# Moving the last eight section lists of a graph kernel from the sums stage into the score stage

**Profiler page.** How to read it: one execution, slowest core, us unless ns; L and a number is a source line. 1 busy time by engine, 2 the same in 40 slices (tenths; PEclk the granted TensorE clock), 3 DMA queues, 4 the chain that set the end, 5 groups by cost and what they waited for, 6 DMA issues and landing times. The chain is left out here.

```text
span 1562.2 us, 34737 instructions
## 1 busy us (share of the span) xinstructions
PE 1165.1 (75%) x9468; PEld 681.7 (44%) x9469; DVE 1066.9 (68%) x2758; ACT 428.7 (27%) x796; POOL 654.7 (42%) x757
## 2 busy tenths in 40 slices
PE   1999999999999933229999646666666555488995
PEld 0444444444444421115555135555555444343442
DVE  8856756666676653436664559999999878555754
ACT  2624434444344440003332000000111111063420
POOL 2665652666610000023331058878878876101110
PEclk9999999999999955559999855666666655689998
DMA  9844645546456002136663888888888887312322
GB/s 364 262 136 136 190 136 175 176 135 188 130 173 209 0 27 82 22 131 214 216 210 105 247 256 250 256 266 270 274 270 286 271 261 250 83 42 81 107 107 81
DMA packets 142073, 276.45 MB, mean 177 GB/s; under 512 B 29530, under 2 KB 43167, under 8 KB 142028
## 3 DMA queue, kind: packets, MB, share of 16 engines
q1 hardware_dynamic: 103404, 160.77, 31.1%
q0 software_dynamic: 28720, 98.25, 21.4%
q10 hardware_dynamic: 9904, 16.92, 3.5%
HBM read 230.29 MB, written 45.60 MB: 177 GB/s over the span
## 5 line engine op out<-in xcount | busy, mean ns | idle before, releaser
L387 PE MATMUL sums_ps_agg<-xs,sums_adj 128*128 128x512 f16 x1024 | 387.5, 378 | 39.7 <-DVE xs L462 33.5
L1894 PE MATMUL att_ps_out<-att_rows,att_weights 128*64 128x65 f32 x4608 | 271.2, 298 | 178.3 <-ACT att_ps_out L1824 95.7
L388 PE MATMUL sums_ps_agg<-xs,sums_adj 128*128 128x512 f16 x1024 | 387.7, 379 | 0.0
L1802 POOL DMA_INDIRECT att_rows<-row_d,att_idx x288 | 316.4, 1099 | 87.6 <-issue 73.5
L1894 PEld LDWEIGHTS att_ps_out<-att_rows,att_weights 128*64 128x64 f32 x4608 | 239.2, 205 | 211.0 <-DVE att_weights L1863 140.4
L1854 DVE TENSOR_TENSOR att_higher<-att_t_bc,att_rows 128x512 f32<-128x512 f32 x288 | 197.0, 684 | 0.0
L1863 DVE TENSOR_TENSOR att_weights<-att_higher,att_edges 128x512 f32<-128x512 f32 x288 | 193.4, 681 | 0.0
L387 PEld LDWEIGHTS sums_ps_agg<-xs,sums_adj 128*128 128x128 f16 x1024 | 98.8, 96 | 165.4 <-issue 36.0
L390 PE MATMUL sums_ps_deg<-sums_one,sums_adj 128*128 128x1 f16 x1024 | 169.5, 166 | 0.0
L302 ACT ACTIVATE sums_begun<-sums_slot_row,sums_leads 32x128 f16<-32x128 f32 x320 | 100.3, 388 | 210.8 <-PE sums_ps_row L369 165.5
L390 PEld LDWEIGHTS sums_ps_deg<-sums_one,sums_adj 128*128 128x128 f16 x1024 | 98.2, 96 | 122.9 <-issue 1.7
(11 more groups left out here) (356 smaller groups left out, 1390.6 us busy)
## 6 DMA issues: line engine op xcount, KB each, us to landing
sums_adj_in<-in_adj_t_dram SPq DMA_DIRECT2D x64, 1024.0 KB
att_t_bc<-trow_d ACTq DMA_DIRECT2D x64, 256.0 KB
row_d<-row_all SPq DMA_DIRECT2D x8, 1056.0 KB, 7.0
xs<-in_x_dram SPq DMA_DIRECT2D x8, 1024.0 KB, 12.5
rel_d<-sums_zeros SPq DMA_DIRECT2D x8, 1024.0 KB, 8.0
agg_d<-sums_agg SPq DMA_DIRECT2D x8, 1024.0 KB, 5.2
node_parts<-agg_d SPq DMA_DIRECT2D x32, 256.0 KB
node_parts<-in_x_dram SPq DMA_DIRECT2D x32, 256.0 KB
```

What stands on the lines that cost most here:

```text
L387: nc.tensor.matmul(ps_agg[:, i, :], block_t, xs[:, j, 0:F], start=(j == 0), stop=False)
L388: nc.tensor.matmul(ps_agg[:, i, :], block_t, xs[:, j, F:2 * F], start=False, stop=(j == NT - 1))
L1802: gp.indirect_dma_start(rows[:, i, :], None, k.row_d, bass.IndirectOffsetOnAxis(ap=idx[q][:, i - begin:i - begin + 1], axis=0), bounds_che ...
L1894: last = nc.tensor.matmul(ps_out[at:at + DH, (DH + 1) * p:(DH + 1) * (p + 1)], weights[:, i, h, :], rows[:, i, (DH + 1) * h:(DH + 1) * (h ...
```

**Old kernel.**

| what | before |
|---|---|
| time, median of 3 (lowest to highest) | 1562.16 us (1561.18 to 1565.93) |
| the profiled execution: its own time, its span | 1564.76 us, 1562.2 us |
| PE (matmul) busy | 1165.1 us, 75% |
| DVE busy | 1066.9 us, 68% |
| ACT busy | 428.7 us, 27% |
| POOL busy | 654.7 us, 42% |
| mean granted TensorE clock | 0.83 |

**Task.**

```python
def reference(x, adj, rel_pair_index, Wq, bq, Wk, bk, W, a1, a2, W1, b1, ..., W4, b4):
    x = layernorm(x + L0(x, adj, ...))
    x = layernorm(x + L1(x, adj, ...))
    return x

# L0: N, H, E, HEADS = 4096, 512, 10000, 8
q = (x[sub] @ Wq.T + bq).reshape(-1, HEADS, DK)
k = (x[obj] @ Wk.T + bk).reshape(-1, HEADS, DK)
att = ((q * k).sum(-1) / sqrt(DK)).T
scores = zeros((HEADS, n, n)).at[:, sub, obj].set(att)
scores = where(adj == 0, -inf, scores)
scores = scores.at[:, di, di].set(1e-07)
factor = softmax(scores, axis=2).sum(axis=0) / HEADS
return factor @ x

# L1, for each of 8 heads
Wh = x @ W
e = leaky_relu(Wh @ a1 [:, None] + Wh @ a2 [None, :], 0.2)
att = softmax(where(adj > 0, e, -9e15))
h = elu(att @ Wh)          # then four dense layers
```

**Change tried.** The lists of the last group's eight sections (56 to 63) are no longer made in the sums stage, whose last pass ends with section 55. The score stage makes them, spread over its first tile, in an order of their own on each engine. There are now two row buffers of two banks each, the five `begun` tiles come from one ScalarE activation over 640 slots (with a new slot row made by GpSimd and VectorE), the stage's `ps_xs`, `ps_xo`, `ps_q`, `ps_k` share the two banks of `ps_att`, and TensorE awaits the weights ahead of the query product instead of at the start of the stage.

```diff
@@ neighbour_sums
-            second(SECS, False, True, True, True)
+            second(SECS, False, True, True, False)
...
             groups(act, second)
-            for c in range(PIECES, LAG):
-                begin(SECS, c)
...
             groups(pe, second)
-            for c in range(PIECES, LAG):
-                choose(SECS, c)
...
             groups(dve, second)
-            for c in range(PIECES, LAG + 1):
-                count(SECS, c)
@@ relation_scores
-        ps_seg, ps_xs, ps_xo = ps("ps_seg", [P, F]), ps("ps_xs", [P, F]), ps("ps_xo", [P, F])
-        ps_q, ps_k, ps_att = ps("ps_q", [P, F]), ps("ps_k", [P, F]), ps("ps_att", [P, 2, F])
+        ps_seg, ps_att = ps("ps_seg", [P, F]), ps("ps_att", [P, 2, F])
+        ps_xs, ps_xo = ps_att[:, 0, :], ps_att[:, 1, :]
+        ps_q, ps_k = ps_xs, ps_xo
+        ps_row = [ps(f"ps_row{b}", [P, F]) for b in range(4)]
+        begun = sb("begun", [TR, 2, FIX, P], f16)
+        marked, found = sb("marked", [P, 2, FIX, P], f16), sb("found", [P, 2, FIX])
+        slot_i, slot_row = sb("slot_i", [NT, FIX * P], i32), sb("slot_row", [NT, FIX * P])
...
+        LAST = NS - SPS
+        def row_of(i, q):
+            at = q % 3 * (P + 1)
+            return ps_row[2 * (i % 2) + q // 3][:, at:at + P + 1]
@@ vector
+            nc.vector.memset(begun[NT:TR, :, :, :], 1.0)
...
             dve.wait_ge(iotas, 1)
+            nc.vector.tensor_copy(slot_row[:, :], slot_i[:, :]).then_inc(slots_ready, 2)
...
+            def count(i):
+                at = dve.value_load(k.tiles[0:1, 1, LAST + i:LAST + i + 1], min_val=0, max_val=(NS - 1) * QMAX)
+                dve.wait_ge(chosen, i + 1)
+                for q in range(FIX):
+                    last = nc.vector.tensor_scalar(marked[:, i % 2, q, :], row_of(i, q)[:, 0:P], ls.slot[:, q:q + 1], 0.0,
+                                                   ALU.is_le, ALU.add, accum_out=found[:, i % 2, q:q + 1])
+                last.then_inc(hits, 1)
+                dve.wait_ge(hits, i + 1)
+                for b, (lo, hi) in enumerate(((0, 3), (3, FIX))):
+                    bases = ps_row[2 * (i % 2) + b][:, 0:(hi - lo) * (P + 1)].rearrange("p (q f) -> p q f",
+                                                                                        f=P + 1)[:, :, P]
+                    last = nc.vector.tensor_tensor(k.index[:, bass.ds(at + lo, hi - lo)], found[:, i % 2, lo:hi], bases,
+                                                   ALU.add)
+                last.then_inc(counted, 1)
+                dve.wait_ge(counted, i + 1)
...
                 step.then(nc.vector.tensor_scalar(away[:, :], same[:, :], BIG, -BIG, ALU.mult, ALU.add))
+                if first:
+                    for i in range(4):
+                        count(i)
                 dve.wait_ge(q_copied, t + 1)
...
                                         ALU.mult).then_inc(attd_ready, 1)
+                if first:
+                    count(4)
+                    count(5)
                 dve.wait_ge(att_spread, t + 1)
...
                 nc.vector.tensor_copy(got.count[:, :], got.valid[:, :]).then_inc(new_ready, 1)
+                if first:
+                    count(6)
+                    count(7)
@@ tensor
-            pe.wait_ge(w_ld, 64)
+            def choose(i):
+                pe.wait_ge(begun_ready, i + 1)
+                if i >= 2:
+                    pe.wait_ge(counted, i - 1)
+                for q in range(FIX):
+                    last = nc.tensor.matmul(row_of(i, q), begun[:, i % 2, q, :], ls.steps[:, LAST + i, :],
+                                            start=True, stop=True, skip_group_check=True)
+                last.then_inc(chosen, 1)
...
+                if first:
+                    choose(0)
+                    choose(1)
                 pe.wait_ge(diag_ready, t + 1)
                 nc.tensor.matmul(ps_seg[:, 0:P], k.ones[:, :], diag[:, :], start=True,
                                  stop=True).then_inc(seg_ready, 1)
...
                 last.then_inc(turned, 1)
+                if first:
+                    choose(2)
+                    pe.wait_ge(w_ld, 64)
                 pe.wait_ge(turned_sb, 2 * (t + 1))
                 for xt, wt, out, b in ((xt_sub, wq, ps_q, 0), (xt_obj, wk, ps_k, 1)):
+                    if first and b == 1:
+                        choose(3)
...
                 last.then_inc(qk_ready, 1)
+                if first:
+                    choose(4)
+                    choose(5)
                 pe.wait_ge(attd_ready, t + 1)
...
                 last.then_inc(att_spread, 1)
+                if first:
+                    choose(6)
                 pe.wait_ge(terms_ready, t + 1)
...
+                if first:
+                    choose(7)
@@ scalar
+            def begin(i):
+                if i >= 2:
+                    act.wait_ge(chosen, i - 1)
+                nc.scalar.activation(begun[0:NT, i % 2, :, :].rearrange("t q p -> t (q p)"), slot_row[:, :], ACT.Sign,
+                                     bias=ls.lead[:, LAST + i:LAST + i + 1]).then_inc(begun_ready, 1)
...
+                if first:
+                    act.wait_ge(slots_ready, 2)
+                    for i in range(4):
+                        begin(i)
                 act.wait_ge(turned, t + 1)
...
+                if first:
+                    begin(4)
+                    begin(5)
                 act.wait_ge(qk_ready, t + 1)
                 nc.scalar.copy(q_sb[:, :], ps_q[:, :]).then_inc(q_copied, 1)
+                if first:
+                    begin(6)
+                    begin(7)
                 act.wait_ge(drop_ready, t + 1)
@@ gpsimd
+            nc.gpsimd.iota(slot_i[:, :], [[1, FIX * P]], base=0, channel_multiplier=0)
             nc.gpsimd.iota(tile_i[:, :], [[1, TABS]], base=0, channel_multiplier=TABS).then_inc(iotas, 1)
```

More of the change, by code:

```diff
@@ L732, in relation_scores @@
         terms = sb("terms", [P, H + 1])
-        ps_seg, ps_xs, ps_xo = ps("ps_seg", [P, F]), ps("ps_xs", [P, F]), ps("ps_xo", [P, F])
-        ps_q, ps_k, ps_att = ps("ps_q", [P, F]), ps("ps_k", [P, F]), ps("ps_att", [P, 2, F])
+        ps_seg, ps_att = ps("ps_seg", [P, F]), ps("ps_att", [P, 2, F])
[5 more added lines that the diff above has]
+        slot_i, slot_row = sb("slot_i", [NT, FIX * P], i32), sb("slot_row", [NT, FIX * P])
+        slots_ready, begun_ready, chosen = sem("slots_ready"), sem("begun_ready"), sem("chosen")
+        hits, counted = sem("hits"), sem("counted")
+        LAST = NS - SPS
+        def row_of(i, q):
+            at = q % 3 * (P + 1)
+            return ps_row[2 * (i % 2) + q // 3][:, at:at + P + 1]
         w_ld, key_ld, tile_done, gath_ld, new_st = (sem("w_ld"), sem("key_ld"), sem("tile_done"), sem("gath_ld"),
@@ L807, in _ @@
                                            ALU.mult, ALU.add).then_inc(table_ready, 1)
+            def count(i):
[13 more added lines that the diff above has]
+                dve.wait_ge(counted, i + 1)
             n = dve.value_load(k.nlist[0:1, 0:1], min_val=0, max_val=RP * RC)
             def tile(t):
+                first = isinstance(t, int) and t == 0
                 step = Chain(dve, dve_step, t * LINKS)
@@ L904, in _ @@
             n = act.value_load(k.nlist[0:1, 0:1], min_val=0, max_val=RP * RC)
-            def tile(t):
+            def begin(i):
[3 more added lines that the diff above has]
+                                     bias=ls.lead[:, LAST + i:LAST + i + 1]).then_inc(begun_ready, 1)
+            def tile(t):
+                first = isinstance(t, int) and t == 0
+                if first:
+                    act.wait_ge(slots_ready, 2)
+                    for i in range(4):
+                        begin(i)
                 act.wait_ge(turned, t + 1)
```

**Outcome.** Change in run time: -1.3%.

| what | before | after |
|---|---|---|
| time, median (lowest to highest) | 1561.67 us (1561.14 to 1565.93) | 1543.7 us (1542.6 to 1544.82) |
| ratio after to before, 95% interval | | 0.9871 [0.9848, 0.9894] |
| the same in a later series of more runs | 1563.3 us (1559.22 to 1566.71) | 1541.11 us (1537.96 to 1546.19), ratio 0.9865 [0.9844, 0.9886] |
| span of the profiled execution | 1562.2 us | 1543.0 us |
| DVE, PE, ACT busy | 1066.9, 1165.1, 428.7 us | 1070.6, 1169.6, 422.5 us |

The account below looks back on a forecast made before the run. The prediction took a chain between engines, none of them full, to bound the kernel; -22.75 - 3.2 + 0.6 + 0.5 + 0.5 = -24.4 us against 1562.16 gave 1538 us, range 1532 to 1543.

Parts of the forecast that it names:

- the tail of the sums stage: End of the sums stage: eight moved sections, about 2.84 us each with nothing else running, leave it whole, -22.75 us.
- gathers start earlier, since the segment product no longer waits for the weights: Score stage start: 4.9 us of slack, less 1.5 to 2 for VectorE's preparations, starts the gathers earlier, -3.2 us.
- fourth section's products between the query and key products: Score stage, TensorE: the fourth moved section's products stand between the query and key products, +0.6 us.
- two counts behind the spread scores, against a gap of 3.9 us: Score stage, while TensorE spreads the scores: two counts need 4 to 5 us against VectorE's idle 3.9, +0.5 us.
- two counts at the end, beside a scatter of 3.7 us: Score stage end: the last two counts run after the new sums beside the store, 0 to +1, taken as +0.5 us.
- The strongest way to no gain: Score stage: eight sections in series on its path give back 22.7 us, time about 1559; chance of within 0.3%: 0.03.

**Why the prediction had the direction and the mechanism, and 1.5 to 1.7 us too much gain in the score stage.**

The prediction was 1538 us (1532 to 1543), from 1562.16 and a sum of -24.4. The median was 1543.7 us, 0.7 above that range; the ratio 0.9871 on 1562.16 gives 1542.0, and the later series had a median of 1541.1. In the traces the two stages that the change touches became 23.2 us shorter together, and 22.9 in a second pair of executions; the rest of the distance to the times arises in the stages behind them.

**Main cause: the tail of the sums stage.** The lists of the last eight sections were made there one after another, 2.84 us each, with nothing beside them. Without them the score stage starts at 569.21 us instead of 592.51, and in a second pair of executions at 568.83 instead of 591.59: 23.3 and 22.8 us. The prediction had 22.75 for this term.

**The score stage took the same work at no cost in length, but not for free.** It is 50.5 us long before and 50.6 after, while VectorE's busy time in it went from 15.9 to 30.9 us. With only the weight wait moved it took 46.15 us, and with only the lists moved 53.94. So the lists cost 3.4 to 4.4 us there, and the later weight wait pays as much; the stage itself repeats within 0.2 us in a second execution of either kernel. Of the 4.4 us, 1.85 are VectorE's preparations (the input of the segment product begins 8.24 instead of 6.39 us into the stage) and 1.45 the counts at the end. Where TensorE still waits for the weights first, the preparations fall mostly into that wait (the segment product begins only 0.6 us later than before), and the lists cost 3.4 us. Every kernel with the lists in the score stage also has the two row buffers and the one activation for a section; what these are worth by themselves no run shows. The Trainium skill's Perfetto Trace Analysis (Optimization Strategy) says that kernels whose contended engine changes over time can gain by interleaving their regimes. The trace agrees: a chain of 22.8 us went into a stage in which VectorE had been idle for 34.6 of 50.5 us.

**The terms inside that stage, as the prediction put them and as the traces have them** (each point as its distance from the stage's first transfer, after less before; two pairs of executions):

| step | predicted | first pair | second pair |
|---|---|---|---|
| gathers start earlier, since the segment product no longer waits for the weights (read at the first transposes) | -3.2 | -2.8 (19.05 to 16.25) | -3.2 (19.29 to 16.05) |
| fourth section's products between the query and key products (read at the query-key product) | +0.6 | +0.7 | +1.0 |
| two counts behind the spread scores, against a gap of 3.9 us (read at the mask of the scores) | +0.5 | +0.5 | +0.5 |
| between there and the scatter | none | +0.2 | +0.2 |
| two counts at the end, beside a scatter of 3.7 us (read at the next stage) | +0.5 | +1.45 | +1.44 |
| sum | -1.6 | +0.1 | -0.1 |

The first three points in the first pair, before and then after:

```profile
611.56 1.12 PE L879 MATMUL score_ps_xs<-ident,score_x_sub 128*128 128x128 f32 x4 [6.66 <-DMA score_old<-stats_d,score_sub_i]
...
626.88 0.69 DVE L836 TENSOR_TENSOR score_qk<-score_q_sb,score_ps_k 128x512 f32<-128x512 f32 x1 [19.90 <-ACT score_q_sb L910]
...
633.75 1.22 DVE L847 TENSOR_TENSOR score_seg_att<-score_ps_att,score_away 128x1024 f32<-128x1024 f32 x1 [3.87 <-PE score_ps_att L891]
```

```profile
585.46 1.12 PE L927 MATMUL score_ps_att<-ident,score_x_sub 128*128 128x128 f32 x4 [6.87 <-DMA score_old<-stats_d,score_sub_i]
...
601.51 0.69 DVE L866 TENSOR_TENSOR score_qk<-score_q_sb,score_ps_att 128x512 f32<-128x512 f32 x1 [3.50 <-ACT score_q_sb L985]
...
608.89 1.23 DVE L880 TENSOR_TENSOR score_seg_att<-score_ps_att,score_away 128x1024 f32<-128x1024 f32 x1
```

**The step that failed is the gap of the last of these terms.** The prediction set two counts of 2.0 to 2.5 us beside a scatter that it took to last 3.74 us, and allowed 0 to 1 us. The counts had about the predicted size: the two took 618.64 - 613.70 = 4.9 us behind the new sums, with VectorE standing for 0.5 us ahead of the first and 0.7 us between them. The profile puts the 0.5 us down to the last products, but VectorE stood as long (0.51 us) in the kernel with one count there, whose products had ended 5.7 us before. What was too long is the gap. The 3.74 us run from the scatter's start to the start of the next stage, and the next stage does not start at once behind the last instruction either: VectorE wrote the last list until 618.64, and the next stage started 1.1 us later, at 619.78, as in each of the four executions with two counts there. The prediction had no such step behind the counts. By that, some 2.6 of the 3.74 us are the scatter's own, an estimate (3.74 - 1.1), as no row shows its end. The scatter, begun at 614.59, would have let the next stage start at 618.33, 1.45 us earlier. With one count there instead of two the next stage followed the scatter's start by 3.68 us again, instead of 5.19, and the stage took 49.13 us, 1.4 less.

**The rest of the terms** came out within half a us. The fourth section's products themselves cost 0.4 us in both pairs (the key product begins 1.44 instead of 1.05 us behind the start of the query's bias product); most of the remaining 0.3 and 0.6 us is the query product ahead of them, which took 5.9 and 6.1 us at a mean granted clock of 0.61 and 0.58, instead of 5.7 and 5.6 us at 0.64. The prediction had no term for it. The gathers' gain differs by 0.4 us between the pairs and is as sized in the second.

**The strongest way to no gain**, that begin, products and count fall in series on the path and give back 22.7 us, did not happen: at most 4.4 us came back.

**What was left out of the sum: how far executions of one kernel lie apart.** In the first pair of traces the last stage took 5.2 us more after the change (198.56 to 203.75), which looks like a gain given back. Executed once more, the kernel before took 201.96 us there and the kernel after 198.27, so a loss of that size is no property of the change; whether one of a us or two is, the runs do not show. The attention stage scatters likewise, 455.2 to 464.0 us over eight executions with the same work. The stages behind the score stage turn a difference of 23 us into spans that differ by 19.2 us in the one pair and by 24.1 in the other. The prediction's range had 5 us on the slow side, and one stage's scatter alone is larger.

The last stage's differences are those of TensorE's granted clock. Its length less TensorE's busy time is 38.0 to 38.7 us in all seven executions without added products, while the busy time itself goes from 160.0 to 165.2 us for the same instructions. The engine stands 17.0 to 17.8 us idle, resumes at 0.50, and the clock rises at a different point of the same work. First the execution with 203.75 us, then the one with 198.27, in the stretches that lie 5.5 us and more behind the first transpose (granted clock in the last column but two; 0.50 is 1.2 GHz, 1.00 is 2.4):

```profile
1353.70:1355.70 2.00, 2.00 (x4) 0.78 (x3) 2.00 (x2) 1.97 (x2) 0.00 (x0) 0.50 0.01 4
```

```profile
1353.00:1355.00 2.00, 2.00 (x6) 0.92 (x5) 2.00 (x2) 1.97 (x2) 0.00 (x0) 1.00 0.01 4
```

Both have TensorE busy throughout; the one ends four matmuls in 2 us, the other six. The first hidden product takes 9.59 us in the one and 7.11 in the other. Two more places, products that follow an idle time of 4.1 to 5.2 us, differ in the same way: 6.77 and 6.27 us in the one, 5.12 and 5.37 in the other. The three differences sum to 5.0 of the 5.5 us. The Trainium skill's TensorE: Matmul & The Clock Gate (What's actually happening) says that the slow clock is the default, that activity releases it, and that the same kernel shows a different number of slow products from run to run. The traces agree: 9.59 and 7.11 us for the same 16 instructions of the same kernel.

**What to carry to other kernels.**

A chain that runs alone at the end of one stage is worth moving whole into the next if the engines that it needs are idle there: its length comes off in full (22.8 to 23.3 us here), and what comes back is its preparation and what overhangs the gaps, here 3.4 to 4.4 us. Size each gap against the work with the pauses between its parts. At the end of a stage set the end of the work against the end of the transfer, and not against the start of the next stage, which comes some time behind the last instruction (1.1 us behind VectorE here). Before a difference of some us in a far stage is put down to a change, look at that stage in a second execution of both kernels.

**What the runs showed of the hardware that was not expected.**

Six products added ahead of the last stage's transposes raised TensorE's granted clock to 1.00. It was back at 0.50 when the transposes were done, which kept the engine busy for little more than half of the time (1.03 to 1.23 of each 2 us); the 16 instructions of the first hidden product then took 9.15 us, hardly less than 9.59. Single executions of the attention stage, with the same instructions, took 455.2 to 464.0 us. That does not follow the granted clock, whose mean was 0.60 in the shortest and 0.63 in the longest; what sets it was not tried and stays open.
